# GpSimd's sum written over the silu product, and x's buffer released by the sum, in a fused attention and feed-forward layer on 8 cores

**Trace summary.** How to read it: one execution, slowest core, us unless ns; L and a number is a source line. 1 busy time by engine, 2 the same in 40 slices (tenths; PEclk the granted TensorE clock), 3 DMA queues, 4 the chain that set the end, 5 groups by cost and what they waited for, 6 DMA issues and landing times.

```text
span 932.7 us, 17536 instructions; the slowest of 8 cores (915.5 to 932.7 us)
## 1 busy us (share of the span) xinstructions
PE 780.6 (84%) x5808; PEld 379.5 (41%) x5808; DVE 634.6 (68%) x838; ACT 581.6 (62%) x817; POOL 368.6 (40%) x265
## 2 busy tenths in 40 slices
PE   1697988898913456887768999999899999999998
PEld 1344444444413455432323444444344444444443
DVE  4294788888739699464457856777758977588522
ACT  1497788888843466664546766767577766767300
POOL 1041223322367351344557854443344444444100
PEclk9998999999965555997999999999999999999999
DMA  9964244342349823466664353342433425243791
GB/s 187 191 93 119 72 103 90 92 94 57 70 86 141 145 71 81 96 148 137 136 137 153 135 171 89 94 149 69 146 91 92 147 80 163 76 127 90 187 372 72
DMA packets 80936, 113.06 MB, mean 121 GB/s; under 512 B 7728, under 2 KB 56880, under 8 KB 80592
## 3 DMA queue, kind: packets, MB, share of 16 engines
q1 hardware_dynamic: 62752, 83.48, 29.2%
q0 software_dynamic: 15072, 25.23, 18.3%
q10 hardware_dynamic: 3024, 3.24, 1.0%
HBM read 116.15 MB, written 29.39 MB: 156 GB/s over the span
## 4 chain that ended last, share of the span: by engine, by line
PE 39%; DMA 12%; POOL 3%; issue 2%; DVE 1%; ACT 1%; SPq 0%; DVEq 0%; POOLq 0%; ACTq 0%
PE PA L927 22%; PE PB L605 17%; DMA res<-xe 7%; DMA xe<-xm 4%; POOL xe L1066 2%; POOL ghi L1073 1%; DMA xe<-res 1%; DMA out<-xe 1%; DVE ghi L961 0%; PE PT L910 0%; DVE yo L995 0%; DVE hm L1004 0%; ACT ghi L1046 0%; DVE xt L976 0%; PE PA L605 0%
## 5 line engine op out<-in xcount | busy, mean ns | idle before, releaser
L1073 POOL TENSOR_TENSOR ghi<-ghi,glo 128x512 f32<-128x512 f32 x128 | 190.2, 1487 | 220.0 <-ACT ghi L1046 219.9
L605 PE MATMUL PB<-xnT,w1t 128*128 128x512 bf16 x768 | 182.9, 381 | 5.1 <-DVE hm L1004 5.1
L961 DVE SCALAR_TENSOR_TENSOR ghi<-hm,ghi 128x512 f32<-128x512 int32 x128 | 118.5, 926 | 49.6 <-POOL ghi L1073 49.6
L333 POOL TENSOR_TENSOR sv<-sv,bmean 128x1024 f32<-128x1024 f32 (+1 forms) x33 | 62.0, 1895 | 181.4 <-DVE bvar L380 181.4
L1028 ACT ACTIVATE ix<-PB,b1i 128x512 bf16<-128x512 f32 x96 | 65.9, 687 | 107.1 <-PE PB L605 74.8
L1004 DVE SCALAR_TENSOR_TENSOR hm<-PB,b1s,ix 128x512 int32<-128x512 f32 x96 | 72.1, 751 | 68.4 <-ACT ix L1028 62.9
L927 PE MATMUL PA<-w2t,hidA 128*128 128x512 bf16 x496 | 118.1, 379 | 0.0
L605 PEld LDWEIGHTS PB<-xnT,w1t 128*128 128x128 bf16 x768 | 75.2, 98 | 97.4 <-issue 8.2
L965 DVE SCALAR_TENSOR_TENSOR yq<-glo,ghi 128x512 int32<-128x512 f32 x128 | 94.7, 740 | 0.2
L1043 ACT ACTIVATE glo<-ix,cg 128x512 f32<-128x512 bf16 x128 | 91.1, 712 | 0.3
L1046 ACT ACTIVATE ghi<-ix,cg 128x512 f32<-128x512 bf16 x128 | 91.0, 711 | 0.0
(11 more groups left out here) (116 smaller groups left out, 1190.8 us busy)
## 6 DMA issues: line engine op xcount, KB each, us to landing
w2t<-w2b SPq DMA_DIRECT2D x98, 256.0 KB, 2.9
xr<-xm SPq DMA_DIRECT2D x16, 512.0 KB, 8.1
w2b<-w POOLq DMA_DIRECT2D x16, 512.0 KB, 7.1
w1t<-w POOLq DMA_DIRECT2D x8, 1024.0 KB, 12.5
xe<-xm SPq DMA_DIRECT2D x32, 256.0 KB, 3.2
res<-xe SPq DMA_DIRECT2D x32, 256.0 KB, 3.4
w2big<-w2b SPq DMA_DIRECT2D x14, 512.0 KB, 11.2
vw<-v_s SPq DMA_DIRECT2D x32, 192.0 KB, 3.5
```

The source lines that it names most:

```text
L333: gp.tensor_tensor(s, s, m.unsqueeze(2).broadcast_to([np_, H, D]), ALU.subtract).then_inc(p_c, 1)
L605: ins = pe.matmul(ps1(g), w1t[:, (i // 4) * 4096 + kc * 512 + (i % 4) * 128:(i // 4) * 4096 + kc * 512 + (i % 4 + 1) * 128], xnT[:, kc * T ...
L961: vraw.step(v.scalar_tensor_tensor(ghi[g % 3][:], hm[g % 3][:], 4.0, ghi[g % 3][:], ALU.mult, ALU.mult))
L1073: gp.tensor_tensor(ghi[g % 3][:], ghi[g % 3][:], glo[g % 3][:], ALU.subtract).then_inc(f_dg, 1)
```

**Timings so far.**

- time, median of 3 runs: 931.17 us (930.97 to 933.93)
- time of the profiled execution: 934.31 us
- its span, slowest core (7): 932.7 us
- spans of the other cores: 915.5 to 927.1 us
- mean granted TensorE clock, core 7: 0.920 of full speed
- PE busy: 780.6 us (84%)
- DVE, ACT, POOL busy: 634.6, 581.6, 368.6 us (68%, 62%, 40%)
- median time to landing of an x load, of a store to res: 3.2 us, 3.4 us
- DMA moved: 113.06 MB, mean 121 GB/s

**Computes.**

```python
def _L0_attn_ref(x, Wq, Wkv, ...):      # 17-wide local attention, 16 heads
    ...
    out = out.reshape(B, L, C)
    return silu(out @ Wout)

def _L0_ffn_ref(x, w1, b1, w2, b2):
    h = jnp.einsum('bsd,df->bsf', x, w1) + b1
    h = float2fix(h, MANT_BITS)
    h = pwlin_gelu_basic(h, MANT_BITS, MANT_BITS)
    h = float2fix(h, MANT_BITS)
    out = jnp.einsum('bsf,fd->bsd', h, w2) + b2
    return float2fix(out, MANT_BITS)

xn = _layernorm(x, axis=-1)
x = x + _L0_attn_ref(xn, ...) + _L0_ffn_ref(xn, ...)
```

**Change tried.** GpSimd writes the sum over the silu product, into att, instead of into xe. The store to res reads att. The load of the x tile two further on waits for GpSimd's sum, where it waited for the store of the tile that was in the buffer, and SyncE issues it ahead of that store. Tanh, which writes att again four tiles later, waits for the store of its buffer, where it waited for the sum; four semaphores count the stores in place of two. The first yo tiles wait for the stores of their own buffers.

```diff
--- before.py
+++ after.py
@@ -180,7 +180,7 @@
         f_silu = sem("f_silu")
         f_r = sem("f_r")
         f_xld = [sem("f_xld0"), sem("f_xld1")]
-        f_rst = [sem("f_rst0"), sem("f_rst1")]
+        f_rst = [sem("f_rst%d" % i) for i in range(4)]
         f_rld = [sem("f_rld0"), sem("f_rld1")]
         f_yo = sem("f_yo")
         f_out = sem("f_out")
@@ -809,7 +809,7 @@
             def _(sync):
                 def x_load(u):
                     if u >= 2:
-                        sync.wait_ge(f_rst[u % 2], 16 * (u // 2))
+                        sync.wait_ge(f_r, u - 1)
                     sync.dma_start(out=xe[u % 2][:], in_=xm[rows(u % 16), (u // 16) * 512:(u // 16 + 1) * 512]
                                    ).then_inc(f_xld[u % 2], 16)
 
@@ -824,8 +824,8 @@
 
                 def r_store(u):
                     sync.wait_ge(f_r, u + 1)
-                    sync.dma_start(out=res[rows(u % 16), (u // 16) * 512:(u // 16 + 1) * 512], in_=xe[u % 2][:]
-                                   ).then_inc(f_rst[u % 2], 16)
+                    sync.dma_start(out=res[rows(u % 16), (u // 16) * 512:(u // 16 + 1) * 512], in_=att[u % 4][:]
+                                   ).then_inc(f_rst[u % 4], 16)
 
                 def w2_load(c):
                     if c >= 6:
@@ -841,9 +841,8 @@
                 sync.dma_start(out=w2first[:].rearrange("p (a n) -> p a n", a=4),
                                in_=w2b[0:512, 0:512].rearrange("(a p) n -> p a n", p=128)).then_inc(f_w2first, 16)
                 for u in range(29):
+                    x_load(u + 2)
                     r_store(u)
-                    if u + 2 < 32:
-                        x_load(u + 2)
                 sync.wait_ge(f_womm, 32)
                 for c in range(2, 6):
                     w2_load(c)
@@ -856,8 +855,8 @@
                     if c == 6:
                         sync.dma_start(out=b2b[:], in_=b2r).then_inc(s_b2, 16)
                     if c == 10:
-                        sync.wait_ge(f_rst[0], 16 * 16)
-                        sync.wait_ge(f_rst[1], 16 * 16)
+                        for i in range(4):
+                            sync.wait_ge(f_rst[i], 16 * 8)
                     if c % 16 == 10 and c < 80:
                         r_load(4 * (c // 16))
                         r_load(4 * (c // 16) + 1)
@@ -983,9 +982,10 @@
                         grp = (st - FC) // 16 - 1
                         if grp == 0:
                             vraw.join(v)
-                            v.wait_ge(f_r, 32)
                         for r in range(4):
                             e = 4 * grp + r
+                            if grp == 0:
+                                v.wait_ge(f_rst[r], 16 * 8)
                             if r < 3:
                                 v.wait_ge(f_bank, 3 * grp + r + 1)
                             else:
@@ -1048,7 +1048,7 @@
                         u = st - 1
                         a.wait_ge(f_womm, u + 1)
                         if u >= 4:
-                            a.wait_ge(f_r, u - 3)
+                            a.wait_ge(f_rst[u % 4], 16 * (u // 4))
                         a.activation(att[u % 4][:], pso(u), AF.Tanh).then_inc(f_silu_t, 1)
                 for e in range(20, 32):
                     a.wait_ge(f_out, e + 1)
@@ -1063,7 +1063,7 @@
                         u = st - 2
                         gp.wait_ge(f_silu, u + 1)
                         gp.wait_ge(f_xld[u % 2], 16 * (u // 2 + 1))
-                        gp.tensor_tensor(xe[u % 2][:], att[u % 4][:], xe[u % 2][:], ALU.add).then_inc(f_r, 1)
+                        gp.tensor_tensor(att[u % 4][:], att[u % 4][:], xe[u % 2][:], ALU.add).then_inc(f_r, 1)
                     if st == 5:
                         gp.dma_start(out=woB[:].rearrange("p (kc j) -> p kc j", j=512),
                                      in_=Wout.rearrange("(kc p) j -> p kc j", p=128)[:, :, 512:1024]).then_inc(s_wo[1], 16)
```

**Effect.** The kernel now needs 2.5% less time.

The changed kernel takes 908.92 us, the median of 4 runs (906.55 to 911.09), against 932.25 us (median of 4) for the kernel before. The ratio is 0.9748, 95% interval 0.9713 to 0.9783: faster by 2.5%. The times and ratios of this document leave out the executions in which one die was markedly slower at a lower granted clock. The profiled execution took 911.09 us, with a span of 909.6 us on its slowest core, now core 2; the other cores lie between 889.1 and 905.4 us.

What follows compares the result with a forecast made beforehand. The first feed-forward section was taken to be bound by GpSimd's sum, store and load through two xe buffers. Output projection 123 us in place of 148, 25 less, minus 3 for collisions: 931 - 22 = 909 us, range 900 to 920.

Steps and rivals of the forecast that it cites:

- The main cause: First feed-forward section: loop of sum, store and load through two xe buffers binds, over 4.3 us a tile.
- The size of what was removed: Output projection in the first feed-forward section: 123 us in place of 148, 25 less, minus 3 us for colliding loads.
- What binds next: First feed-forward section: the two output-projection banks bind next, 7.6 us for two tiles, 3.8 each.
- The 3 us for collisions: First feed-forward section: 3 us taken off the gain for x loads that collide with stores and weight loads.
- The strongest way to the other side: Load and store on one queue slow to over 8 us a load; GpSimd and Tanh wait: 931 to 936 us; slower 0.03.

**Why the prediction was right.**

The prediction was 909 us, range 900 to 920; measured were 908.92 us. That the two agree to 0.1 us is luck: the section gave less than forecast, and a gain behind it that was not forecast made up for that.

**The main cause.** The first feed-forward section was bound by a loop through two x buffers: GpSimd's sum, the store of the sum to DRAM, and only then the load of the x tile two further on. The change takes the store out of the loop. With the sum still written to att and Tanh still waiting for the store, but the load made to wait for the store again and issued behind it, the kernel took 931.75 us, ratio to before 0.9977 (interval 0.9946 to 1.0007), against 0.9748 for the whole change, and GpSimd's idle time for x was 63.5 us, as against 58.5 before and 7.8 after. With the release kept and only the order in the queue turned round (store first), it took 910.10 us. So the release is the gain, and neither the place of the sum nor the order of issue is.

**The size of what was removed: right, a little too large.** The prediction took 25 us off the section and gave 3 back for collisions of loads, 22 us in all. The means over the eight cores are 144.7 us before and 125.2 after, 19.5 us less, and 17.7 us less from slowest core to slowest core. Another 2.8 us came behind the section, where before GpSimd's late sums still left TensorE idle for 2.7 us between 520 and 560 us on the slowest core; the prediction had nothing for that.

**What binds next: right, in the main.** The prediction named the turn through the two output-projection banks (Identity, Gelu, Tanh, silu product, then two matmul groups), 3.8 to 3.85 us a tile. Clean turns of the changed kernel take 7.62 us for two tiles, 3.81 each, and with GpSimd's sum cut to 8 of 512 columns all eight cores run at 3.78 us. When Tanh and the silu product were moved to the head of their step, which opens that turn, the section fell from 125.2 to 119.6 us although the full sums were there. The time of that kernel, 897.52 and 910.60 us in two runs (ratio 0.9678, interval 0.9559 to 0.9797), does not tell it from the changed one.

**The 3 us for collisions: a fair size, for the most part the wrong cause.** The prediction took them off for x loads that collide with stores and weight loads. Waiting for x costs little: with the store issued first GpSimd idled 17.4 us for x in the section on average, with the change as it is 7.1 us, and the section took 125.6 and 125.2 us. Two cores may be exceptions: in the changed kernel core 4 had an x load of 9.51 us in its chain of waits and core 5 a store of 12.16 us, with sections of 128.3 and 128.1 us; what that cost was not separated. With GpSimd's sum over 8 of 512 columns the section was 118.9 to 119.2 us on every core, so the 6.1 us between that and 125.2 us come with GpSimd's sums. The traces put most of them down to VectorE held up by GpSimd; no run holds VectorE up without changing anything else. Once x comes in time, GpSimd's sum and its difference often run end to end, and a VectorE operation that reads two SBUF tiles (the slope operation, usually 0.68 us) has been seen to last until GpSimd stops: 5.10 us across three GpSimd operations, with TensorE idle 3.46 us behind it. VectorE's silu product, which reads one SBUF tile and one PSUM tile, took 0.675 to 0.689 us in all 32 cases there, beside GpSimd or not. Most of the holding was there before: the two VectorE operations of a step that read two SBUF tiles (the slope operation and the one behind it, which makes yq) add up to 53.3 us in the section before, 58.1 us after and 44.8 us with the narrow sum, means over eight cores. The loop through the x buffers hid it; once that loop is open, it lengthens the turn through the banks. The Trainium skill, SBUF — State Buffer, section "Who interferes with whom", has it that a DVE instruction with two SBUF inputs contends with a GpSimd instruction that reads SBUF, and that one with at most one SBUF input, outside the two-port performance modes, does not. By that rule, the traces agree (0.68 to 5.10 us for the one, 0.675 to 0.689 us for the other).

**The strongest way to the other side did not come.** It had load and store slow each other to over 8 us a load, with Tanh waiting for its buffer besides. Landing times did rise at the median, 3.2 to 3.7 us for loads and 3.4 to 4.8 us for stores, as DMA work was packed closer (0.69 of the DMA engines' time in the section on the slowest core, 0.59 before); single loads did take over 8 us, up to 8.2 us on that core and 10.4 us on core 4. But a turn of two tiles has 7.6 us for a sum of 1.5 and a load of 3.7, and of the eight cores only core 5 had Tanh wait for a store, 0.6 us in all.

**Left open.** Core 2's section took 129.1 us and core 0's 120.1 us in one execution of the same program. Their slope operations add up to 33.59 and 27.10 us, so the hold-ups differ. Cores 4 and 5, at 128.3 and 128.1 us, have slope operations of only 27.6 and 27.4 us; there it is the operation that makes yq, with 35.4 and 33.8 us (27.2 on core 0) and up to 3.8 us for a single one. What sets how often they are held on a core was not tried.

**What to carry to other kernels.**

When the chain of waits of a kernel alternates between a store and a load of the same buffer, write the result into a buffer that is free anyway (here the one that held the other operand) and let the consuming operation release the load; the gain is the loop's time per tile less that of the next loop, so work that one out from durations before forecasting. Then look at what the freed engine shares with its neighbours: GpSimd that no longer waits runs its operations end to end, and VectorE operations with two SBUF inputs pay for it (here up to 5.10 us in place of 0.68). Put what the next stage waits for ahead of such operations: with Tanh and the silu product first in their step the section was 5.6 us shorter, although VectorE was held longer.

**What the runs showed of the hardware.**

A VectorE operation can be held through several GpSimd operations, not only through the one that runs when it is issued: 5.10 us on record for a 0.68 us operation, across three GpSimd operations of 1.28, 1.26 and 1.25 us that each began after the VectorE operation's recorded start. In the kernel before, where GpSimd waited for x, it took at most 2.83 us in the section on any core; with GpSimd's sums cut to 128x8 at most 0.97 us on seven cores and 1.67 us on the eighth.

The hold reached TensorE's clock: behind the 3.46 us that TensorE stood still, the granted clock was 0.50 from 411 to 416 us, and eight matmuls took 3.57 us in place of 1.89.
